# Narrow units of a causal attention layer spread inside each cell, row maxima paced by estimated time, and the value product of the first layer issued in one piece

## The diff under test

Three things are changed in the list of steps; the arithmetic and the number of steps stay as they are.

1. `spread` gives the order of a cell's key blocks in the causal layers: the three narrow units no longer stand together at the cell's end. In a cell of 8 units the order is 0 5 1 6 2 3 7 4, in one of 16 the narrow ones come after the units 0, 4 and 8. A cell of four units keeps its order.
2. `plan` paces the maxima by an estimated time: a unit counts for 0.45 plus its share of 512 columns, a max step for twice 0.2 plus its share of 512 columns, a rotary step for once that. Before, every unit and every step counted for one. In layer a an m token takes one step, unless the next is over 0.4 rounds late; the "neg" steps do not count.
3. In layer a a round is "msmps" (the first of a cell "msmsp"), with the value product of all columns in one piece. Before, and still in layers b and c, it is two halves: "mspmsp" and "msmspp".

```diff
--- before.py
+++ after.py
@@ -60,10 +60,10 @@
 SLOTS = 2
 QRING = 4
 VW = DH + 1
-CELL = "mspmsp"
-CELL_FIRST = "msmspp"
-HALVES = CELL.count("p")
-LEAD = 3
+ROUND = {"a": ("msmps", "msmsp"), "b": ("mspmsp", "msmspp"), "c": ("mspmsp", "msmspp")}
+LATE = {"a": 0.4, "b": None, "c": None}
+LEAD, RAMP = 3, 6
+OVERHEAD, FIXED, EXTRA = 0.45, 0.2, 0.0
 MTR_AFTER, SUF_DUE, OTR_DUE = 1.4, 0.25, 3.5
 
 
@@ -84,11 +84,13 @@
     def __init__(self, name, causal, zeros, rope, sem):
         self.name, self.causal, self.zeros, self.rope = name, causal, zeros, rope
 
+        self.order, self.order_first = ROUND[name]
+        self.halves = self.order.count("p")
         self.cells = [(c, g) for c in range(NC) for g in range(NG)]
         self.units, self.first, self.last = [], [], []
         for n, (c, g) in enumerate(self.cells):
             self.first.append(len(self.units))
-            for sb in range(BPC * (c + 1) if causal else NB):
+            for sb in self.spread(c) if causal else range(NB):
                 self.units.append((n, sb, max(0, sb - BPC * c) * P if causal else 0))
             self.last.append(len(self.units) - 1)
         self.n_unit = len(self.units)
@@ -128,6 +130,17 @@
         self.suffix_ready = s("suffix_ready")
         self.chain = s("chain")
 
+    @staticmethod
+    def spread(c):
+
+        whole, narrow = [*range(BPC * c + 1)], [*range(BPC * c + 1, BPC * (c + 1))]
+        order = []
+        for i, sb in enumerate(whole):
+            order.append(sb)
+            while narrow and len(whole) * (len(narrow) - 3) + 3 * i + 2 >= 0 and (i + 1) * 3 > (3 - len(narrow)) * len(whole):
+                order.append(narrow.pop(0))
+        return order + narrow
+
     def diagonal(self, u):
         n, sb, off = self.units[u]
         return self.causal and sb >= BPC * self.cells[n][0]
@@ -139,26 +152,37 @@
     def plan(self):
 
 
-        ahead, marks = [], []
+        ahead, marks, cost = [], [], 0.0
+        length = [OVERHEAD + (CH - off) / CH for _, _, off in self.units]
+        start = np.concatenate([[0.0], np.cumsum(length)])
+        rounds = np.arange(-RAMP, self.n_unit + 1)
+        clock = np.concatenate([np.arange(-RAMP, 0) * length[0], start])
+        time_of = lambda x: float(np.interp(x, rounds, clock))
+        costs = []
         for n, (c, g) in enumerate(self.cells):
             if self.rope and g == 0:
                 ahead += [("ar", tb, i) for tb in range(BPC * c, BPC * (c + 1)) for i in range(c + 1)]
             ahead += [("max", x) for x in self.cell_jobs[n]]
-            marks.append((self.first[n] - LEAD, len(ahead)))
+            for step in ahead[len(costs):]:
+                w = min(CH, (step[1] + 1) * P - step[2] * CH) if step[0] == "ar" else self.jobs[step[1]][5]
+                costs.append((1 if step[0] == "ar" else 2) * (FIXED + w / CH))
+            costs[-1] += EXTRA
+            marks.append((time_of(self.first[n] - LEAD), sum(costs)))
 
 
         pace = [marks[0]]
         while pace[-1] != marks[-1]:
             x0, y0 = pace[-1]
             pace.append(max(marks[marks.index(pace[-1]) + 1:], key=lambda m: ((m[1] - y0) / (m[0] - x0), m[0])))
-        round_of = lambda k: float(np.interp(k, [y for _, y in pace], [x for x, _ in pace]))
-        due, soonest = [], -LEAD
-        for k, step in enumerate(ahead):
+        due, soonest, spent = [], -LEAD, 0.0
+        for step, cost in zip(ahead, costs):
+            spent += cost
             if step[0] == "max":
                 before = self.q_after[self.jobs[step[1]][0]]
                 if before is not None:
                     soonest = max(soonest, self.first[before + 1] + 1)
-            due.append((max(round_of(k + 1), soonest), step))
+            at = float(np.interp(spent, [y for _, y in pace], [x for x, _ in pace]))
+            due.append((max(float(np.interp(at, clock, rounds)), soonest), step))
         done = {step: x for x, step in due}
         for n in range(len(self.cells)):
             due.append((done["max", self.cell_jobs[n][-1]], ("neg", n)))
@@ -167,14 +191,17 @@
                 due.append((self.last[n] - SUF_DUE, ("suf", n)))
             due.append((self.last[n] + OTR_DUE, ("otr", n)))
         due = [step for _, step in sorted(due, key=lambda x: x[0])], [at for at, _ in sorted(due, key=lambda x: x[0])]
-        self.steps, at = [], 0
+        at, late = sum(x <= 0 for x in due[1]), LATE[self.name]
+        self.steps = due[0][:at]
         for u in range(self.n_unit + LAG):
             k = u - LAG
-            order = CELL_FIRST if k > 0 and k in self.first else CELL
+            order = self.order_first if k > 0 and k in self.first else self.order
             seen = {"m": 0, "s": 0, "p": 0}
             for token in order:
                 if token == "m":
-                    while at < len(due[0]) and due[1][at] <= u + seen["m"] / order.count("m"):
+                    now, taken = u + seen["m"] / order.count("m"), 0
+                    while at < len(due[0]) and due[1][at] <= now and (taken < 1 or late is None or due[1][at] < now - late):
+                        taken += due[0][at][0] != "neg"
                         self.steps.append(due[0][at])
                         at += 1
                 if token == "s" and u < self.n_unit:
@@ -901,14 +928,14 @@
                                 pe.wait_ge(L.mask_done, L.mask_no[u] + HG)
                             else:
                                 pe.wait_ge(L.exp_done, HG * (u + 1))
-                        size = (CH - off) // HALVES
+                        size = (CH - off) // L.halves
                         t0 = off + half * size
                         for j in range(HG):
                             v0 = (sb_ * H + g * HG + j) * VW
                             ins = mm(PS[32 * j:32 * j + 2 * DH, 7 * CH + t0:7 * CH + t0 + size], VX[:, v0:v0 + 2 * DH],
                                      PT[:, u % SETS, j, t0:t0 + size], start=first and half == 0, stop=last, tile_position=(0, 32 * j),
                                      skip_group_check=True)
-                        if half == HALVES - 1:
+                        if half == L.halves - 1:
                             ins.then_inc(L.pv_done, 1)
 
                 pe.wait_ge(L.slot_free, len(L.ring))
...
```

More of the change, by code:

```diff
@@ L1011, in attention @@
                             sc.activation(EM[:, n % 2], MX[:, n % 2], ACT.Exp, scale=-1.0).then_inc(L.weight_done, 1)
-                    if step[0] == "pv" and step[2] == HALVES - 1 and step[1] in L.last:
+                    if step[0] == "pv" and step[2] == L.halves - 1 and step[1] in L.last:
                         n = L.last.index(step[1])
```

## The program it belongs to

```python
scores = jnp.einsum('bthd,bshd->bhts', q, k)
mask = jnp.tril(jnp.ones((T, T), dtype=scores.dtype))
scores = scores * mask
attn = jax.nn.softmax(scores / T ** 0.5, axis=-1)
out = jnp.einsum('bhts,bshd->bthd', attn, v).reshape(B, T, H * Dh)
```

## Baseline

| | before |
|---|---|
| median time | 2822.34 us |
| the profiled execution: its own time | 2804.57 us |
| its span | 2802.5 us |
| TensorE matmuls busy (page) | 2555.6 us, 91% |
| VectorE busy | 1900.6 us, 68% |
| ScalarE busy | 1308.3 us, 47% |
| mean granted clock of TensorE | 0.909 |

### One profiled run, no edit

How to read it: one execution, slowest core, us unless ns; L and a number is a source line. 1 busy time by engine, 2 the same in 40 slices (tenths; PEclk the granted TensorE clock), 3 DMA queues, 4 the chain that set the end, 5 groups by cost and what they waited for, 6 DMA issues and landing times.

```text
span 2802.5 us, 46301 instructions
## 1 busy us (share of the span) xinstructions
PE 2555.6 (91%) x17992; PEld 1275.1 (45%) x17992; DVE 1900.6 (68%) x4253; ACT 1308.3 (47%) x2582; POOL 170.8 (6%) x559
## 2 busy tenths in 40 slices
PE   8699999999999999799999999976789999999995
PEld 5344444435655565244444444343344445444444
DVE  5667676844445444899999999748647677566608
ACT  2145565672111111188888888840024444445551
POOL 0221110100000000000000000000011100000000
PEclk9568786989999999599999999998759999999998
DMA  7310000000000003500000000002711000000000
GB/s 245 102 33 13 13 13 1 7 1 19 1 1 0 16 1 124 111 7 13 13 7 13 13 7 7 2 16 75 218 53 32 13 9 13 7 2 7 2 31 31
DMA packets 61404, 90.54 MB, mean 32 GB/s; under 512 B 13440, under 2 KB 25984, under 8 KB 61056
## 3 DMA queue, kind: packets, MB, share of 16 engines
q1 hardware_dynamic: 61184, 87.57, 11.0%
HBM read 54.76 MB, written 31.46 MB: 31 GB/s over the span
## 4 chain that ended last, share of the span: by engine, by line
PE 54%; DVE 34%; DMA 3%; SPq 3%; issue 2%; ACT 2%; DVEq 0%; POOL 0%; ACTq 0%
DVE MP L1240 22%; PE PS L908 12%; PE PS L697 11%; PE PS L842 8%; PE PS L879 7%; PE PS L890 6%; PE PS L799 4%; PE PS L888 2%; DVE JUNK L1237 2%; DVE WC L1237 2%; ACT PF L1008 1%; PE PS L863 1%; SPq L468 1%; SPq L479 1%; DVE ST L1069 1%
## 5 line engine op out<-in xcount | busy, mean ns | idle before, releaser
L1008 ACT ACTIVATE PF<-PS 128x512 f32<-128x512 f32 (+3 forms) x2304 | 1170.2, 560 | 807.1 <-PE PS L890 398.4
L1240 DVE TENSOR_REDUCE MP<-PS 128x2 f32<-128x1024 f32 x704 | 852.5, 1224 | 82.5 <-PE PS L842 78.6
L908 PE MATMUL PS<-PF,VX 128*32 128x256 f32 (+3 forms) x9216 | 725.4, 394 | 0.1
L842 PE MATMUL PS<-KFR,QRR 48*128 48x512 f32 (+3 forms) x1920 | 495.0, 520 | 77.3 <-DVE MP L1240 30.1
L879 PE MATMUL PS<-QRR,KFR 50*128 50x512 f32 (+3 forms) x1920 | 411.4, 425 | 18.6 <-DMA QRR<-MR 8.8
L842 PEld LDWEIGHTS PS<-KFR,QRR 48*128 48x128 f32 x1920 | 194.3, 203 | 436.3 <-issue 241.3
L908 PEld LDWEIGHTS PS<-PF,VX 128*32 128x32 f32 x9216 | 193.3, 112 | 348.9 <-issue 252.6
L651 POOL TENSOR_SCALAR_AFFINE_SELECT PF<-PF 128x128 f32<-128x128 f32 x512 | 146.8, 295 | 2171.8 <-ACT PF L1008 2165.6
L879 PEld LDWEIGHTS PS<-QRR,KFR 50*128 50x128 f32 x1920 | 195.0, 200 | 92.5 <-ACT PF L1008 64.3
L697 PE MATMUL PS<-HT,WA 128*128 128x512 f32 x512 | 221.1, 592 | 0.0
L890 PE MATMUL PS<-WAR 128*128 128x512 f32 (+3 forms) x640 | 220.0, 426 | 0.0
(11 more groups left out here) (138 smaller groups left out, 2204.7 us busy)
## 6 DMA issues: line engine op xcount, KB each, us to landing
KFR<-parts_a_k SPq DMA_DIRECT2D x96, 64.0 KB, 3.1
KFR<-parts_b_k SPq DMA_DIRECT2D x96, 64.0 KB, 3.6
KFR<-parts_c_k SPq DMA_DIRECT2D x96, 64.0 KB, 3.1
QRR<-parts_a_q SPq DMA_DIRECT2D x78, 64.0 KB, 2.3
QRR<-parts_b_q SPq DMA_DIRECT2D x78, 64.0 KB, 2.3
QRR<-parts_c_q SPq DMA_DIRECT2D x78, 64.0 KB, 2.3
parts_a_q<-PF SPq DMA_DIRECT2D x8, 512.0 KB, 3.6
parts_a_k<-PF SPq DMA_DIRECT2D x8, 512.0 KB, 3.9
```

Of the source, the lines that this page charges most:

```text
L842: ins = mm(bank(slot + h, w), Q[rows, t0:t0 + P], KS[rows, o:o + w], start=True, stop=True)
L908: ins = mm(PS[32 * j:32 * j + 2 * DH, 7 * CH + t0:7 * CH + t0 + size], VX[:, v0:v0 + 2 * DH], PT[:, u % SETS, j, t0:t0 + size], start=firs ...
L1008: sc.activation(PT[:, u % SETS, j, off:CH], bank(4 + e % RING2, CH - off), ACT.Exp).then_inc(L.exp_done, 1)
L1240: ins = v.reduce_max(dst, src, AX.X)
```

## Measured

Slower: a run takes 2.5% more time than it did.

The changed kernel takes 2889.1 us (median of 11 runs, 2865.84 to 2907.45) against 2815.03 us (10 runs, 2799.78 to 2836.57): a ratio of 1.0251, 95% interval 1.0207 to 1.0295. By the medians it is slower by 74 us, by the ratio by about 71. The profiled execution took 2856.0 us, less than any of the 11 timed ones, so its trace shows the change at its best.

A forecast was written before the change was run, and what follows sets the result against it. It took TensorE and VectorE as both full on layer a's whole units, with the low clock the larger loss. Gains of 33, 8 and 3 us, layer b nothing, made 44 off 2822: 2778 us, within 2735 to 2822.

The forecast's parts named there:

- The value product in fewer pieces saves up to 35 us, 8 us counted.: Layer a: 160 pieces fewer save at most 0.22 us each, 35 us; 8 us counted, since it counts only where TensorE bounds.
- Spreading and pacing take the long waits out of the cell ends; half of the 65 us lost to the low clock comes back, 33 us.: Mainly layer a, at cell ends: removing long waits for VectorE recovers half of a bound near 65 us, 33 us.
- the two slow stretches: Layer a: two 70 us windows, 151 exponentials at clock 0.66 to 0.71, would need 102 us and not 140: 38 us.
- The bound of 65 us: Low-clock loss: 38 us in two slow windows plus some 30 us in others between 210 and 560 us.
- Layer c: 3 us less.: Layer c: a clock near 1.00 and short waits leave only 3 us to gain.
- The way to the other side: Whole product delays next scores, small waits every round lower the clock: near 2850 us; slower by over 2% had chance 0.05.

## Looking back

### Why the prediction was wrong

The forecast was 44 us less than 2822 us; the kernel became 74 us slower (2889.1 against 2815.03 us).

**The main cause.** About half of the loss is the value product in one piece in layer a: alone it made the kernel slower by 1.5% (2839.37 us, ratio 1.0147), and TensorE then waited 49.3 us for exponentials in that layer, 1.7 us before. The other half is the new order of units and maxima: with the product back in halves, 1.2% stayed (ratio 1.0116). Together they make 2.65%, and 2.51% was measured. The halves are rough, as the intervals are 1.5 and 1.0 points wide and ten runs with the product in halves scatter from 2817.55 to 2911.8 us.

**"The value product in fewer pieces saves up to 35 us, 8 us counted."** This step failed. The fixed part of a piece is saved: 512 columns start to start take 0.99 us in one piece, where two halves took twice 0.57, and the products were busy for 28 us less. But the sum counted TensorE's own time only. A round also feeds ScalarE, which is busy for 1.09 us with the two exponentials of a pair of heads (0.60 us each, overlapping) and took up pairs 1.18 us apart at the closest. With a product of 1.0 us between them, the two score steps of a round started 1.66 and 1.18 us apart, where the second figure already holds a wait of 0.46 us for a free bank. The full round grew from 2.47 to 2.84 us. With the product still whole but both max steps moved between the score steps, the round took 2.60 us and these waits fell from 49.3 to 18.0 us, which shows that the spacing made the waits and the longer round. That kernel was no faster (2867.92 us, at a mean clock of 0.890), so how much of the 1.5% the spacing itself accounts for isn't shown.

**"Spreading and pacing take the long waits out of the cell ends; half of the 65 us lost to the low clock comes back, 33 us."** This step failed too. In the profiled execution the two slow stretches that this term was taken from did run at a higher clock (0.92 and 0.80 where 0.71 and 0.66 stood), but the time that layer a spent at the low clock hardly changed, 249 us after 254, because other stretches did worse (0.67 for 0.83 from 210 to 280 us, 0.69 for 0.83 from 350 to 420). Over all runs compared, the mean clock fell from 0.911 to 0.894. Alone, spreading cost 1.65% and pacing 4.76%. The step took for granted that waits moved elsewhere in a cell would no longer bring the clock down. The profile shows 7 falls in layer a, 10 before, but one was followed by 72 us at the low clock (41 us at most before), and five waits for VectorE of 1.09 to 1.26 us stand there, where none was over 0.85 us before. The bound of 65 us was also taken from a stretch with 104 exponentials in which VectorE was busy for 32.24 of 70 us only; the stretch before it had 98 at a higher clock (0.92), with VectorE busy for 59.62 us.

**"Layer c: 3 us less."** It took 24.8 us more in the profile. The pace by estimated time put three or more steps for VectorE side by side in 16 places (3 before) on two slots; the third waited 1.2 to 1.35 us, and behind three of five such waits after 2200 us the clock fell. With at most one step at a time in layer c, save late ones, the layer took 688 us and not 712, though the kernel as a whole was no faster (2841.95 us). That the prediction did not go through the new list for such runs was its omission.

**The way to the other side** named in the prediction had the right place, and its mechanism in part. It said that a whole product keeps TensorE from the next scores, that small waits in every round would then lower the clock, and that the time would be near 2850 us. The waits came, and the first thing they cost was their own length: from 449 to 602 us the clock stayed at 1.00 with 0.45 us of waiting in nearly every full round, and the round still grew from 2.47 to 2.84 us. But the clock also fell behind waits of this size. In the 20 us before the fall at 377 us, which lasted 72 us, no wait was longer than 0.59 us (timeline of TensorE, and a window of 4 us with busy of PE, PEld, DVE, ACT, POOL, clock, DMA share, GB/s):

```profile
373.41 0.28 PE L874 MATMUL PS<-IDF,NM 128*32 128x128 f32 x1 [0.54 <-DVE MP L1267]
374.54 0.51 PE L869 MATMUL PS<-KFR,HTR 48*128 48x512 f32 x2 [0.59 <-DVE MP L1267]
```

```profile
378.00:382.00 4.00, 3.74 (x16) 1.23 (x9) 1.34 (x3) 1.99 (x5) 0.00 (x0) 0.50 0.00 1
```

Nor was a wait of over 1 us needed in the kernel before, where the longest one ahead of any of the ten falls of layer a was 0.85 us. The Trainium skill, "TensorE: Matmul & The Clock Gate", section "A second HAM failure mode: psum-queue depth-cycling", describes a kernel in which frequent small idle times between groups of matmuls make the clock swing. The fall at 377 us agrees with that, and the 153 us at 1.00 show that such waits can also go on for long without it. How much of the loss the small waits caused through the clock isn't shown.

**What stays open.** What ends a stretch at the low clock isn't settled. With the same steps in layer a, one execution stood at 0.50 and 0.53 up to 400 us, another at 0.56 and 0.64, with TensorE shown busy for 94% or more of all four stretches. Why spreading alone lowers the clock wasn't isolated either, nor why pacing alone is worse than pacing with spreading. The same page of the Trainium skill, section "What's actually happening", says that one and the same kernel can start with different numbers of matmuls at the low clock from run to run, by where they fall in time; the executions here vary too, and by more than a start, with 2782.54 us at a mean clock of 0.920 and 2819.99 us at 0.903 for the kernel before.

### What to carry to other kernels

Where an engine works in a round for two others, look at how far apart its deliveries start, not only at the sum of its work: one piece of 1.0 us between two deliveries cost 0.37 us a round, though it saved 0.15 us of work. When a list of steps is spread by a pace, count the runs of steps on the same slots that come out of it; a third step on two slots waited up to 1.35 us, and the granted clock fell behind several of these waits, though not behind all. And where the clock moves between executions of one kernel, as here by about 20 us for 0.01, compare layers and clocks over several runs before a gain is put down to a change.

### What the runs showed of the hardware

An exponential of 512 columns lasts 0.60 us, and the second of a pair of heads starts 0.49 us after the first, so a pair takes 1.09 us; a pair of maxima takes 1.22 us. Both last the same at either level of TensorE's clock (medians of 0.597 and 0.595 us, 1.226 and 1.226 us, in layer a of the kernel before). A value product of 256 columns takes 0.57 us start to start at the high clock and 1.01 us at the low one. The granted clock stayed at 1.00 for over 150 us with an idle 0.45 us in nearly every full round of 2.84 us, but it fell at 377 us behind waits of 0.44 to 0.59 us; in layer c it fell behind single waits of 1.13 to 1.35 us and stayed up behind others of 1.19 and 1.35 us. Once low, it stayed low for 3 to 286 us of a layer while TensorE was shown busy nearly all the time: layer a of the kernel with at most one step at a time in layer c spent its first 286 us there.
